# Side operations of two attentions moved from VectorE to GpSimd and ScalarE, and the second weight of a feed-forward made stationary

**Profiler page.** The page is one execution under the profiler, slowest core; times in us unless marked ns, Lnnn a source line. Parts: engine busy times, 40 slices in busy tenths (PEclk is TensorE's granted clock), DMA queues, the critical chain, the costliest instruction groups (busy, mean ns, idle before and its releaser), DMA issues.

```text
span 874.8 us, 12173 instructions
## 1 busy us (share of the span) xinstructions
PE 726.7 (83%) x3899; PEld 312.5 (36%) x3899; DVE 669.7 (77%) x1808; ACT 375.3 (43%) x777; POOL 117.1 (13%) x342
## 2 busy tenths in 40 slices
PE   3897699999999838889937479899999899984885
PEld 2555122222222205565414234333433333332542
DVE  7636589999999836356996899989866999515598
ACT  2311127777777733102005014536777656772100
POOL 8001301000010100000000003302224412221000
PEclk9755659999999976556978559969999999996698
DMA  4200302210000000000000513332200000000001
GB/s 125 73 1 0 90 1 84 84 58 23 14 13 10 12 13 0 1 12 0 1 0 1 144 56 98 104 97 62 62 8 9 17 11 8 8 8 7 0 1 48
DMA packets 20373, 29.83 MB, mean 34 GB/s; under 512 B 5539, under 2 KB 14003, under 8 KB 20307
## 3 DMA queue, kind: packets, MB, share of 16 engines
q1 hardware_dynamic: 20310, 29.06, 12.2%
HBM read 18.25 MB, written 6.16 MB: 28 GB/s over the span
## 4 chain that ended last, share of the span: by engine, by line
PE 48%; DVE 40%; issue 4%; ACT 3%; DMA 3%; SPq 1%; POOL 0%; DVEq 0%; ACTq 0%; POOLq 0%
DVE MX L1175 16%; PE PS L771 11%; PE PS L753 10%; PE PS L723 8%; DVE X L1070 6%; PE PS L523 3%; PE PS L599 3%; ACT PR L850 2%; DVE XD L1232 2%; PE PS L549 2%; PE PS L602 2%; PE PS L600 2%; PE PS L614 1%; PE PS L517 1%; DVE st L909 1%
## 5 line engine op out<-in xcount | busy, mean ns | idle before, releaser
L850 ACT ACTIVATE PR<-PS 128x512 f32<-128x512 f32 (+3 forms) x640 | 301.5, 539 | 210.0 <-PE PS L753 208.9
L1175 DVE TENSOR_REDUCE MX<-PS 128x1 f32<-128x512 f32 (+3 forms) x560 | 341.0, 665 | 52.3 <-PE PS L726 29.0
L723 PE MATMUL PS<-KSB,QSA 72*128 72x512 bf16 (+3 forms) x640 | 227.9, 382 | 41.4 <-DVE MX L1175 17.0
L753 PE MATMUL PS<-QSA,KSB 75*128 75x512 bf16 (+3 forms) x640 | 216.1, 363 | 7.6 <-ACT PR L850 6.3
L771 PE MATMUL PS<-PR,V 128*16 128x512 f32 (+3 forms) x1280 | 155.7, 554 | 3.5 <-ACT PR L850 1.3
L500 POOL TENSOR_SCALAR_AFFINE_SELECT PR<-PR 128x128 f32<-128x128 f32 x256 | 74.7, 300 | 425.7 <-ACT PR L850 421.7
L753 PEld LDWEIGHTS PS<-QSA,KSB 75*128 75x128 bf16 x640 | 60.2, 100 | 184.4 <-ACT PR L850 130.6
L723 PEld LDWEIGHTS PS<-KSB,QSA 72*128 72x128 bf16 x640 | 65.5, 103 | 115.4 <-DVE MX L1175 58.5
L798 ACT ACTIVATE XD<-PS 128x512 f32<-128x512 f32 x24 | 17.7, 764 | 155.2 <-PE PS L517 155.2
L1070 DVE SCALAR_TENSOR_TENSOR X<-PS,SEL,X 128x128 f32<-128x128 f32 x256 | 71.3, 344 | 3.1 <-PE PS L614 1.4
L614 PE MATMUL PS<-We,XD 128*128 128x512 f32 x128 | 66.5, 652 | 3.8 <-DVE X L1070 3.7
(11 more groups left out here) (179 smaller groups left out, 589.0 us busy)
## 6 DMA issues: line engine op xcount, KB each, us to landing
QSA<-scr_q SPq DMA_DIRECT2D x96, 96.0 KB
KSB<-scr_k SPq DMA_DIRECT2D x60, 96.0 KB
XD<-OG SPq DMA_DIRECT2D x128, 32.0 KB
scr_q<-XD SPq DMA_DIRECT2D x8, 384.0 KB, 3.6
scr_k<-XN SPq DMA_DIRECT2D x4, 384.0 KB, 4.2
X<-in_L_attn_queries SPq DMA_DIRECT2D x2, 512.0 KB, 3.8
out_x<-X SPq DMA_DIRECT2D x2, 512.0 KB, 2.6
We<-in_L_ffn_We SPq DMA_DIRECT2D x1, 512.0 KB
```

Of the source, the lines that this page charges most:

```text
L723: mm = pe.matmul(dst[:, o:o + w], QS[0:SHIFT_ROW, 2 * b + c, 4 * g + i, st * P:(st + 1) * P], keys_of(b, 4 * g + i, t0, w)[0:SHIFT_ROW], s ...
L753: pe.matmul(score_bank(n)[:, 0:CH - off], keys_of(b, 4 * g + i, tt * P, P)[0:ROWS], QS[0:ROWS, 2 * b + c, 4 * g + i, off:CH], start=True, ...
L850: act.activation(PR[:, n % NSLOT, off:CH], score_bank(n)[:, 0:CH - off], ACT.Exp)\
L1175: dve.tensor_reduce(MX[:, u % 2, t0 // CH, st, i0:i0 + nh], bank(m % 4)[:, 0:nh * w].rearrange("p (i t) -> p i t", i=nh), AX, ALU.max)\
```

**Timings so far.**

| what | us |
|---|---|
| time, median of 3 | 884.7 |
| profiled execution: its own time / its span | 876.65 / 874.8 |
| TensorE busy | 726.7 (83%) |
| VectorE busy | 669.7 (77%) |
| ScalarE busy | 375.3 (43%) |
| GpSimd busy | 117.1 (13%) |
| chain that ended last: TensorE / VectorE | 48% / 40% |

**Computes.**

```python
def ffn0(x):    # gates (softmax over 8, top 2) choose K = 512 tokens of 1024 for each expert and batch
    ...
    h = gelu(einsum('ebkd,edh->ebkh', xg, W1) + b1)      # 8 experts, 32 hidden
    o = einsum('ebkh,ehd->ebkd', h, W2) + b2
    return scatter_add(zeros, seq_ids, o)

def attn0(x):   # 16 heads of 8; keys and values are inputs of 512 rows
    q, k, v = relu(x @ Wq.T + bq), relu(keys @ Wk.T + bk), relu(values @ Wv.T + bv)
    a = softmax(qh @ kh.T / sqrt(8)) @ vh
    return transposed_heads(a) + x

def attn1(x):   # causal, batches of 1024 rows
    q, k, v = split(x @ W_qkv)
    q, k = layernorm(q) * q_scale, layernorm(k) * k_scale
    return (softmax(mask(q @ k.T / sqrt(8))) @ v) @ W_out

x = x + 0.5 * ffn0(ln(x));  x = x + attn0(ln(x));  x = x + 0.5 * ffn0(ln(x))
x = x + 0.5 * ffn1(ln(x));  x = x + attn1(ln(x));  x = x + 0.5 * ffn1(ln(x))
```

**Patch.** In the first feed-forward W2 is the loaded weight and the tokens are the columns: three products for each chunk of 512 tokens, the bias in a single one of 24 rows (its three parts are stacked once by DMA, and the selection is written three times). ScalarE copies the result out of PSUM and TensorE transposes it back to tokens on the partitions. In both attentions the split of the maximum goes to GpSimd, with VectorE's reduction now giving the negative maximum, and the copy of the shift rows goes to ScalarE. In the causal attention GpSimd also normalises the queries and keys of chunks 1 to 3, splits them, and multiplies by the reciprocals of the softmax sums for all but the last chunk. Semaphores are counted apart for the ring items that VectorE and that ScalarE free.

```diff
-        b2r = sb("b2r", [E, D])
+        b2t = sb("b2t", [3 * E, D])
+        b2r = b2t[0:E, :]
+        b2s = b2t[:, :].bitcast(BF16)[:, 0:D]
...
+        SEL3 = PR[:, 4, 0:NT * 3 * E // 2].bitcast(BF16).rearrange("p (n r e) -> p n r e", r=3, e=E)
...
                 stack(KS0[0:SHIFT_ROW, 4 * g:4 * g + 4, :], scrA, 0, g, False, "k0_stack")
+            sp.wait_ge(sm("b2p"), 1)
+            for part in range(3):
+                load(b2s[E * part:E * (part + 1), :], b2parts[:, part, :], "b2s_in")
...
+            def shift_parts(a, u):
+
+                if a == 1 and attention_units()[u][1] == 1:
+                    pool.wait_ge(sm("mtop1"), u // 8 * 4 + u % 4 + 1)
+                pool.wait_ge(sm(f"mxfree{a}"), maxima_done(a, u))
+                if u >= 2:
+                    pool.wait_ge(sm(f"mtc{a}"), u - 1)
+                low, hi, mid = MX[:, u % 2, 0], MP[:, u % 2, :, 0:4], MP[:, u % 2, :, 4:8]
+                link(pool.tensor_copy(hi, low))
+                link(pool.tensor_tensor(MR[:, :, :], low, hi, ALU.subtract))
+                link(pool.tensor_copy(mid, MR[:, :, :]))
+                pool.tensor_tensor(MP[:, u % 2, :, 8:12], MR[:, :, :], mid, ALU.subtract).then_inc(sm(f"mp{a}"), 1)
+                pool.wait_ge(sm(f"mp{a}"), u + 1)
+
...
             for step in PLAN[0]:
+                if step[0] == "M" and step[2] == max_items(attention_units()[step[1]], 0)[-1]:
+                    shift_parts(0, step[1])
...
+            def normalise(c, i):
+
+                n, w = 4 * c + i // 2, i % 2
+                if i == 0:
+                    pool.wait_ge(sm("stats"), c // 2 + 1)
+                pool.tensor_scalar(RAW[:, n, w, :], RAW[:, n, w, :], mvb[:, n, w, 0:1], rsb[:, n, w:w + 1],
+                                   ALU.subtract, ALU.mult).then_inc(sm("qkn"), 1)
+
+            def split_piece(c, i):
+
+                src, dst = QF1[:, i // 4, :], PARTS[i // 4]
+                if i == 0:
+                    pool.wait_ge(sm("mxfree1"), freed_by_dve(1, ring_base(1) + ring_steps(1).index(("Q", c)) + 2))
+                if i % 4 == 0:
+                    pool.wait_ge(sm(f"scr1_{2 * (c - 1) + i // 4}"), 16)
+                    link(pool.tensor_copy(dst[:, 0, :], src))
+                elif i % 4 == 1:
+                    link(pool.tensor_tensor(src, src, dst[:, 0, :], ALU.subtract))
+                elif i % 4 == 2:
+                    link(pool.tensor_copy(dst[:, 1, :], src))
+                else:
+                    pool.tensor_tensor(dst[:, 2, :], src, dst[:, 1, :], ALU.subtract).then_inc(sm("parts1"), 1)
+
+            def context(c, i):
+
+                cols = slice(c * CH + i * CH // FP, c * CH + (i + 1) * CH // FP)
+                pool.wait_ge(sm("rden1"), FP * c + i + 1)
+                pool.tensor_tensor(NUM[:, cols], NUM[:, cols], DEN[:, cols], ALU.mult).then_inc(sm("ctx"), 1)
+
             n = 0
             for step in PLAN[1]:
+                if step[0] == "M" and step[2] == max_items(attention_units()[step[1]], 1)[-1]:
+                    shift_parts(1, step[1])
+                elif step[0] == "N":
+                    normalise(step[1], step[2])
+                elif step[0] == "R":
+                    split_piece(step[1], step[2])
+                elif step[0] == "F" and step[1:3] != (B - 1, S // CH - 1):
+                    context(step[1] * (S // CH) + step[2], step[3])
                 if step[0] != "E":
                     continue
...
-                    mm = pe.transpose(bank(2 + q % 2)[0:E, (n % 4) * P:(n % 4 + 1) * P], SEL[:, n, :], ident[:, :])
+                    at = bank(2 + q % 2)[:, (n % 4) * P:(n % 4 + 1) * P]
+                    if k in (0, 2):
+                        mm = pe.matmul(at[0:3 * E], SEL3[:, n].rearrange("p r e -> p (r e)"), identb[:, :], start=True, stop=True)
+                    else:
+                        mm = pe.transpose(at[0:E], SEL[:, n, :], ident[:, :])
...
-                for n in range(NT):
-                    q = n // 4
-                    if n % 4 == 0:
-                        pe.wait_ge(sm("hm"), before("hm", k) + 2 * q + 2)
-                        pe.wait_ge(sm("t8"), before("t8", k) + NCH)
-                        if q == 0:
-                            pe.wait_ge(sm(f"b2p{k}"), 1)
-                        if q >= 2:
-                            pe.wait_ge(sm("xadd"), before("xadd", k) + q - 1)
-                    dst = bank(2 + q % 2)[:, (n % 4) * P:(n % 4 + 1) * P]
-                    cols = slice(n * P, (n + 1) * P)
-                    pe.matmul(dst, HID[:, 0, cols], W2[:, 0, :], start=True, stop=False)
-                    pe.matmul(dst, HID[:, 1, cols], W2[:, 1, :], start=False, stop=False)
-                    for part in range(3):
-                        mm = pe.matmul(dst, T8B[:, cols], b2parts[:, part, :], start=False, stop=part == 2)
-                    mm.then_inc(sm("y"), 1)
+                if k == 0:
+                    pe.wait_ge(sm("b2s_in"), 16 * 3)
+
+                def tokens_first(q):
+
+                    pe.wait_ge(sm("ytc"), before("ytc", k) + q + 1)
+                    if q >= 2:
+                        pe.wait_ge(sm("xadd"), before("xadd", k) + q - 1)
+                    for n in range(4 * q, 4 * q + 4):
+                        pe.transpose(bank(2 + q % 2)[:, (n % 4) * P:(n % 4 + 1) * P], XT[:, n * P:(n + 1) * P], ident[:, :])\
+                            .then_inc(sm("y"), 1)
+
+                for q in range(NCH):
+                    cols = slice(q * CH, (q + 1) * CH)
+                    pe.wait_ge(sm("hm"), before("hm", k) + 2 * q + 2)
+                    if q >= 2:
+                        pe.wait_ge(sm("ytc"), before("ytc", k) + q - 1)
+                    pe.matmul(bank(q % 2), b2s, T8B[:, cols], start=True, stop=False)
+                    pe.matmul(bank(q % 2), W2[:, 0, :], HID[:, 0, cols], start=False, stop=False)
+                    pe.matmul(bank(q % 2), W2[:, 1, :], HID[:, 1, cols], start=False, stop=True).then_inc(sm("yt"), 1)
+                    if q >= 1:
+                        tokens_first(q - 1)
+                tokens_first(NCH - 1)
...
-                    act.activation(dst, bank(2 + q % 2)[0:E, :], ACT.Copy).then_inc(sm("t8"), 1)
+                    act.activation(dst, bank(2 + q % 2)[0:(3 * E if k in (0, 2) else E), :], ACT.Copy).then_inc(sm("t8"), 1)
...
                             .then_inc(sm("hid"), 1)
                         n += 1
                 copy_t8(k)
+                for q in range(NCH):
+                    act.wait_ge(sm("yt"), before("yt", k) + q + 1)
+                    act.activation(XT[:, q * CH:(q + 1) * CH], bank(q % 2), ACT.Copy).then_inc(sm("ytc"), 1)
...
-                    if step[0] == "E":
+                    if step[0] == "T":
+                        u = step[1]
+                        item = shift_item(a, u)
+                        act.wait_ge(sm(f"mxp{a}"), item + 1)
+                        if u >= 2:
+                            act.wait_ge(sm(f"mrow{a}_{u % 2}"), 16 * (u // 2))
+                        act.activation(MT[:, u % 2, :], bank(item % 4)[0:12, 0:CH // 2].bitcast(BF16), ACT.Copy)\
+                            .then_inc(sm(f"mtc{a}"), 1)
...
+                selv = SEL3.rearrange("p (b j) r e -> p b r e j", b=B)
                 for b in range(B):
-                    dve.tensor_tensor(selv[:, b], PT[:, b], CA[:, b], ALU.add).then_inc(sm("sel"), 1)
+                    ties, above = (t[:, b].unsqueeze(1).to_broadcast([P, 3, E, J]) for t in (PT, CA))
+                    dve.tensor_tensor(selv[:, b], ties, above, ALU.add).then_inc(sm("sel"), 1)
                 n = 0
...
                     rsqrt(rsb[:, b * J:(b + 1) * J, :].rearrange("p n w -> p (n w)"),
-                          mvb[:, b * J:(b + 1) * J, :, 1].rearrange("p n w -> p (n w)"), 1e-6)
+                          mvb[:, b * J:(b + 1) * J, :, 1].rearrange("p n w -> p (n w)"), 1e-6, "stats")
+                    dve.wait_ge(sm("stats"), b + 1)
...
                     if step[0] == "M":
                         _, u, (st, t0, w, i0, nh) = step
                         dve.wait_ge(sm(f"mxp{a}"), m + 1)
+                        if u >= 2 and step[2] == max_items(units[u], a)[0]:
+                            dve.wait_ge(sm(f"mp{a}"), u - 1)
                         dve.tensor_reduce(MX[:, u % 2, t0 // CH, st, i0:i0 + nh],
-                                          bank(m % 4)[:, 0:nh * w].rearrange("p (i t) -> p i t", i=nh), AX, ALU.max)\
-                            .then_inc(sm(f"mxfree{a}"), 1)
+                                          bank(m % 4)[:, 0:nh * w].rearrange("p (i t) -> p i t", i=nh), AX, ALU.max,
+                                          negate=True).then_inc(sm(f"mxfree{a}"), 1)
                         m += 1
                         if step[2] != max_items(units[u], a)[-1]:
                             continue
 
-                        dve.wait_ge(sm(f"mxfree{a}"), m)
-                        if u >= 2:
```

(103 more changed lines are left out.)

9 lines of the change are left out of this document (1 added, 8 removed).

**Effect.** Faster: a run takes 4.6% less time than it did.

The changed kernel takes 844.83 us (median of 4 runs, 842.27 to 847.22) against 884.47 us for the kernel before in the same session (880.34 to 893.1): a ratio of 0.9539, with a 95% interval from 0.9463 to 0.9615, so about 40 us less. The profiled execution of it took 847.22 us over a span of 845.5. One execution of this study, of 859.65 us, lies over 1.5% above the fastest of its kernel, counts as slow and is left out of the ratios and of every comparison.

The account below looks back on a forecast made before the run. It took TensorE's token tiles in the feed-forward's second product and nearly full VectorE and TensorE in attention as the bounds. Terms of 13, 9 and 11 us sum to 33: 852 us, range 836 to 868.

Parts of the forecast that it names:

- The feed-forward: 13 us forecast: Second product of the first feed-forward: 15 us instead of 25, 6.5 of the 10 kept, 13 for both times.
- The first attention: 9 us forecast: First attention: each of 16 units sheds 1.3 us of VectorE work, TensorE has some 0.6 us of slack; 9 us.
- The causal attention: 11 us forecast: Second attention: VectorE sheds about 40 us, 20 could be won between 500 and 600, about half given back; 11 us.
- The way to the other side: Both attentions: GpSimd's program order stalls TensorE 1.5 us in each of 32 units, clock falls; 895 us, slower 0.03.

**Why the prediction was right, and where its terms were not.**

The prediction was 852 us, 836 to 868, and faster by over 1% with a chance of 0.92; 844.8 us was measured, 40 us less instead of 33. The direction and the range held. Two of its three terms were not what it said, and that the sum came so near is in part luck: the first attention brought about 6 us less than its term and the causal one 11 to 12 more.

**Cause of the outcome.** Two things add up. With the feed-forward change alone the kernel took 875.1 us against 886.9, 12 us less; with the moves in the attentions alone it took 860.8, 26 us less. Undone in the changed kernel, the move of the split of the maxima was worth 19 us (863.7 us with the split back on VectorE) and that of the chunk preparation 6 to 8 (852.95 us), so these two, if they add, account for about all of the 26. About 3.4 of the 26 us come from the first attention (230.3 and 227.0 us in the two profiles); the rest, an estimate of 22 to 23 us, from the causal one. And there the time goes with TensorE's granted clock, more than with VectorE's busy time. The causal attention is worked in two batches, units 0 to 7 with the preparation before them and units 8 to 15. Their length and mean clock, in one execution of each of eight kernels:

| kernel | first batch us, clock | product | second batch us, clock | product |
|---|---|---|---|---|
| before | 183.2, 0.82 | 150 | 128.8, 0.99 | 128 |
| feed-forward change alone | 181.3, 0.81 | 147 | 141.6, 0.86 | 122 |
| attention moves alone | 173.2, 0.85 | 147 | 125.6, 1.00 | 126 |
| all of the change | 173.5, 0.85 | 147 | 126.9, 0.99 | 126 |
| all, chunk preparation back on VectorE | 176.9, 0.83 | 147 | 128.5, 0.97 | 125 |
| all, split of the maxima back on VectorE | 179.8, 0.81 | 146 | 131.9, 0.96 | 127 |
| all, split back in the last 8 units | 167.4, 0.89 | 149 | 130.6, 0.97 | 127 |
| all, split back in the other 24 units | 184.3, 0.77 | 142 | 129.9, 0.96 | 125 |

The lengths differ by 10 and 13%; the products lie, but for one in each batch, within 146 to 150 and 125 to 128. Those two, 142 and 122, belong to the batches with the lowest clock, so the product is not a constant, only nearer to one than the length. The busy times say it more directly. In all eight executions TensorE is idle for 22 to 28 us of the first batch and 8 to 11 of the second, while the same products keep it busy for 141.5 us (at 0.89) to 162.4 (at 0.77) in the first and for 116.0 (at 1.00) to 133.6 (at 0.86) in the second. So the lengths differ mainly by how much of the batch runs at 1.2 GHz. VectorE's busy time orders them only in part: the longest first batch has 136.7 us of it, that of before 158.4, and with the same work on every engine a first batch took 173.5 us in one execution and 167.4 in another. Over the whole kernel the granted clock was 0.802 to 0.824 in 14 timed runs of the kernel before, 0.821 to 0.841 with the feed-forward change alone, 0.832 to 0.840 with the attention moves alone, and 0.857 to 0.860 with all of the change.

The Trainium skill's page "TensorE: Matmul & The Clock Gate" (Part 1: The HAM clock gate (the "warmup" mystery)) says that the throttled state is the default and activity releases it. The rows agree on two levels, 0.50 and 1.00, and show a rise in the midst of work (0.50 and then 0.99 in the second product of the changed kernel); but they also have 25.4 us at 0.50 in which TensorE counts as busy throughout, so they do not bear out the rule by themselves.

**The feed-forward: 13 us forecast, 12 measured, 14 in the profiles.** The step said that the product would shrink from 25 to 15 us, that VectorE's addition, moments and normalisation would then set the end, and that 6.5 of the 10 us would stay. This held: 7.2 and 7.1 us were kept, and in the last 10 us of the stretch VectorE was busy for 9.2 and TensorE for 2.2. One part was missed without harm: with W2 kept, TensorE rose to 2.4 GHz after the first chunk, so the products took 13 us instead of 15; the 2 us more were lost to VectorE's chain.

**The first attention: 9 us forecast, 3.4 found.** The step counted 0.6 us of TensorE's slack in each of 16 units of 12 us. It was mis-sized, and by a reading: the window that it rests on has TensorE busy for 68.47 of 70 us, which is 0.26 us a unit and 4 us in all. Before, the twelve units from 139 to 283 us took 12.0 us in the mean (11.3 to 12.7 from one copy of the shift rows to the next). After, the same twelve take 11.7 in the mean, with TensorE busy 46.7 of 46.7 us in the middle of them: 0.34 us a unit was all there was. Of the two moves in this attention, the gain is that of the copy of the shift rows. From the first maxima to the transposes behind the attention, two executions with neither move took 230.3 and 229.2 us, four with both 227.0 to 227.3, and the two in which the copy alone had left VectorE 224.9 and 224.3. Windows of this stretch, in the kernel before, the changed kernel, and the changed kernel with the split back on VectorE in all 32 units and in 24 (stretch, length, busy us of TensorE, weight loads, VectorE, ScalarE and GpSimd, granted clock, DMA share, GB/s):

```profile
100.80:331.13 230.33, 204.83 (x1096) 57.43 (x1094) 203.27 (x426) 143.78 (x274) 14.65 (x14) 0.91 0.12 34
93.40:320.36 226.96, 203.91 (x1095) 57.48 (x1093) 185.61 (x346) 154.30 (x291) 31.70 (x82) 0.91 0.13 35
95.40:320.34 224.94, 202.12 (x1095) 57.23 (x1094) 195.80 (x410) 154.05 (x291) 14.65 (x14) 0.92 0.13 35
94.70:319.04 224.34, 201.65 (x1096) 57.13 (x1094) 195.78 (x410) 153.94 (x291) 14.64 (x14) 0.92 0.13 35
```

In these executions the copy is worth about 5 us, and the split on GpSimd takes about 2.5 of them back; with mean clocks of 0.91 and 0.92, part of the 2.5 us may be the clock's.

**The causal attention: 11 us forecast, 12 in the profiles, 22 to 23 by the medians.** The step sized the gain by VectorE's work (about 40 us off, 20 of them to be won early, half given back). VectorE did lose 38 us in the two batches, and the size that the profiles show came out, but the sum had no term for the clock. It took the profile of before as typical, an execution of 876.65 us, below all 18 timed ones, whose second batch ran at 0.99. The kernel with the feed-forward change alone, with the same attention code, lost 12.8 us in that batch, where the clock was 0.86. Its fall came right after 6 us in which VectorE was busy for 5.66 us and TensorE for 4.68. But in such stretches of the profile of before (first line) and of the changed kernel (the other two) TensorE was busy for 4.90, 4.54 and 4.79 of 6 us, and the clock stayed up:

```profile
672.40:678.40 6.00, 4.90 (x43) 2.08 (x43) 5.57 (x13) 4.39 (x12) 2.53 (x9) 1.00 0.04 10
645.40:651.40 6.00, 4.54 (x45) 1.82 (x38) 5.80 (x10) 3.10 (x9) 4.00 (x16) 1.00 0.02 5
657.40:663.40 6.00, 4.79 (x41) 1.73 (x41) 5.67 (x10) 4.09 (x9) 3.55 (x14) 1.00 0.02 5
```

So a wait of this length does not tell whether the clock falls. How much the clock is worth is shown by one program: with the split of the maxima back on VectorE in all units, two executions took 858.5 us at a clock of 0.845 and two took 869 at 0.821.

**The way to the other side.** The forecast named GpSimd's program order, with shift rows and masks held behind split pieces and TensorE stalled for 1.5 us in each of 32 units, as the way to 895 us (these 48 us on top of 852 would make 900; what makes 895 of them is not said). GpSimd did stand on the chain early in the causal attention: five normalising pieces took 3.91 us from 491.59 on, ahead of the first masks, in the order shown here (timeline of GpSimd, changed kernel).

```profile
489.33 1.15 POOL L549 TENSOR_TENSOR XN<-XN 128x512 bf16<-128x512 f32 x1
...
491.59 3.91 POOL L533 TENSOR_SCALAR QSA<-QSA,mvb,rsb 128x128 f32<-128x128 f32 x5
495.46 0.54 POOL L573 TENSOR_SCALAR_AFFINE_SELECT PR<-PR 128x128 f32<-128x128 f32 x2
```

But the chain that ended last has only 5% of GpSimd in all, and giving the preparation back to VectorE did not make the kernel faster but slower (852.95 us against 844.83, ratios 0.961 and 0.954, with intervals that overlap), though VectorE does a normalising piece in 0.34 us and GpSimd in 0.86. The Trainium skill's "GPSIMD Engine Reference" (section 4.1, Engine selection) gives GpSimd about twice VectorE's time for operations of two inputs and calls those of one input roughly line-rate. Here two inputs cost 1.157 against 0.680 us, 1.7 times, and the normalising piece with one tensor as input 0.864 against 0.341, 2.5 times; the measurement decides. The slower engine can still pay, since it has the time: in the first batch GpSimd is busy for 79.9 of 173.5 us even with the moved work, where VectorE was for 158.4 of 183.2 before.

**What stays open.** What starts a fall of the clock in one execution and not in another of the same code was not found, nor by which step VectorE's relief raises it; the runs show only that with the attention moves the clock of the whole kernel was higher in every execution (0.832 and above) than in the 15 executions of the kernel before whose clock is on record (at most 0.831). In the causal attention, the copy of the shift rows and the products with the reciprocals were not tried alone.

**What to carry to other kernels.**

Where TensorE's granted clock moves between 0.5 and 1, multiply the length of a stage by its mean clock before and after, and compare TensorE's idle time: if the products nearly agree and the idle time stays, the stage is worth what its clock is worth. Work taken from another engine can pay in this way; that it did so here by keeping TensorE from waiting is not shown, for its idle time in the first batch went only from 28.1 to 25.6 us. One profile is one execution; compare its time with the timed runs, and where it is faster than all of them, ask which stage was lucky. Work that is moved off a busy engine may cost 1.7 to 2.5 times as much on an idle one and still pay, and one move can pay in one stage and cost in another, as the split of the maxima did: look at each stage by itself.

**What the runs showed of the hardware.**

In the second product of the kernel before, TensorE counted as busy for 25.4 of 25.4 us, with 18.7 us of weight loads, and the clock stayed at 1.2 GHz; in the changed kernel, where the weights stay and 512 columns stream, it rose to 2.4 GHz within the same stage. ScalarE needs 585 ns for a 12x512 bf16 copy out of PSUM that VectorE did in 418. VectorE's addition for the selection, widened from 64 to 192 elements with a bf16 result, took 1,147 ns instead of 269.
